# Five layer norms begun a stage early, weight rounding spread over the heads of the third attention, and a narrower sum of squares in the last attention

**Profiler page.** One profiled execution on the slowest core, in us unless ns is written; L12 is line 12 of the kernel. 1 busy time (PEld: TensorE's weight loads), 2 busy tenths in 40 slices (PEclk: granted clock), 3 DMA queues, 4 the chain that ended last, 5 costly groups with the idle time before them and its releaser, 6 DMA issues. The chain is left out here.

```text
span 3094.5 us, 44830 instructions
## 1 busy us (share of the span) xinstructions
PE 2861.9 (92%) x16417; PEld 2482.4 (80%) x16452; DVE 1972.3 (64%) x3494; ACT 1386.0 (45%) x3409; POOL 1318.5 (43%) x1177
## 2 busy tenths in 40 slices
PE   7999999999977896789999998989999999999967
PEld 6888888888765784678888886878999999999945
DVE  5777777778764787779888874344444444444453
ACT  3656556566531673234444432214444344443520
POOL 6455445545421754365555530013434444443430
PEclk9999999999987898999999999999999999999988
DMA  4122112212121002111111103100101000000000
GB/s 133 49 58 60 58 51 61 61 50 65 43 83 40 18 5 69 31 45 45 42 38 39 38 16 125 43 22 21 28 21 28 25 24 25 25 28 19 17 28 28
DMA packets 77816, 131.86 MB, mean 43 GB/s; under 512 B 10016, under 2 KB 23584, under 8 KB 77216
## 3 DMA queue, kind: packets, MB, share of 16 engines
q1 hardware_dynamic: 68096, 112.09, 12.2%
q10 hardware_dynamic: 9504, 16.91, 1.7%
HBM read 114.23 MB, written 14.75 MB: 42 GB/s over the span
## 5 line engine op out<-in xcount | busy, mean ns | idle before, releaser
L89 PE MATMUL a_pa<-a_wo,a_ot 128*128 128x512 f32 x2304 | 538.5, 391 | 10.3 <-issue 7.5
L89 PEld LDWEIGHTS a_pa<-a_wo,a_ot 128*128 128x128 f32 x2304 | 429.7, 188 | 105.9 <-issue 13.1
L362 DVE SCALAR_TENSOR_TENSOR a_nf_acc<-a_nf_t,a_nf_acc 128x512 f32<-128x512 bf16 (+1 forms) x462 | 403.1, 873 | 42.4 <-ACT a_nf_t L316 11.4
L316 ACT ACTIVATE a_nf_t<-a_nf_w,a_nf_shifts 128x512 bf16<-128x512 f32 (+1 forms) x495 | 321.7, 709 | 204.0 <-DVE a_nf_w L346 174.4
L89 PE MATMUL a_pa<-h_t,a_wqk 128*128 128x512 f32 x1536 | 373.1, 395 | 1.7 <-DVE h_t L773 1.7
L89 PEld LDWEIGHTS a_pa<-h_t,a_wqk 128*128 128x128 f32 x1536 | 281.8, 188 | 56.4 <-DVE h_t L773 1.9
L89 PE MATMUL a_pa<-a_wv,ctx_t 128*128 128x512 f32 x960 | 233.0, 399 | 29.1 <-POOL a_wv L532 15.5
L89 PE MATMUL a_pa<-ctx_t,a_wqk 128*128 128x512 f32 x960 | 226.8, 393 | 21.5 <-POOL a_wqk L1651 21.2
L89 PEld LDWEIGHTS a_pa<-a_wv,ctx_t 128*128 128x128 f32 x960 | 180.6, 191 | 66.8 <-issue 15.5
L89 PEld LDWEIGHTS a_pa<-ctx_t,a_wqk 128*128 128x128 f32 x960 | 181.2, 189 | 60.8 <-POOL a_wqk L1651 23.2
L1009 POOL TENSOR_TENSOR a_prob<-a_prob,a_inv 128x512 f32<-128x512 f32 x128 | 130.6, 1042 | 182.5 <-DVE a_inv L1375 182.5
(11 more groups left out here) (360 smaller groups left out, 5979.2 us busy)
## 6 DMA issues: line engine op xcount, KB each, us to landing
a_raw<-in_a_w SPq DMA_DIRECT2D x288, 256.0 KB, 2.6
a_nf_w<-in_nf ACTq DMA_DIRECT2D x32, 256.0 KB, 2.7
nf_rounded<-a_nf_acc ACTq DMA_DIRECT2D x32, 256.0 KB, 2.0
f_rows<-nf_rounded SPq DMA_DIRECT2D x22, 256.0 KB, 3.0
ctx_kept<-ctx_t SPq DMA_DIRECT2D x1, 4096.0 KB, 17.1
ctx_t<-ctx_kept SPq DMA_DIRECT2D x1, 4096.0 KB, 14.6
f_cols<-nf_rounded SPq DMA_DIRECT2D x11, 256.0 KB, 3.7
a_ctx_raw<-in_ctxt SPq DMA_DIRECT2D x4, 512.0 KB, 6.3
```

What stands on the lines that cost most here:

```text
L89: ins = nc.tensor.matmul(out, lhs(a), rhs(b), start=first and i == 0, stop=last and i == 2)
L316: self.nc.scalar.activation(self.t[:, m % NF4_RING, cols], self.w[:, p % 2, cols], ACT.Identity, bias=self.shifts[:, u - 2:u - 1], scale=s ...
L362: ins = nc.vector.scalar_tensor_tensor(acc, t, c, acc, inner, outer)
```

**Timings so far.**

| what | value |
|---|---|
| time, median of 3 runs | 3103.66 us |
| profiled execution, its own time | 3096.28 us |
| its span | 3094.5 us |
| TensorE busy | 2861.9 us (92%) |
| VectorE, ScalarE, GpSimd busy | 1972.3, 1386.0, 1318.5 us |
| 1400 to 1900 us (heads of stage a2): TensorE, VectorE busy | 481.42, 412.53 of 500 us |
| 2125 to 2940 us (heads of stage a3): TensorE, VectorE, ScalarE busy | 808.01, 357.15, 377.57 of 815 us |
| 2940 to 3094 us (end of a3, stage f3): TensorE busy | 106.95 of 154 us, granted clock 0.85 |

**Reference program.**

```python
def _layernorm(x, axis=-1, eps=1e-05):
    m = jnp.mean(x, axis=axis, keepdims=True)
    v = jnp.var(x, axis=axis, keepdims=True)
    return (x - m) / jnp.sqrt(v + eps)

    x = x + _L0_xattn_ref(_layernorm(x), ctx, ...)     # stage a0
    x = x + _L0_ffn_ref(_layernorm(x), ...)            # stage f0
    x = x + _L1_xattn_ref(_layernorm(x), ctx, ...)     # stage a1
    x = x + _L1_ffn_ref(_layernorm(x), ...)            # int8 product, start of stage a2
    x = x + _L2_xattn_ref(_layernorm(x), ctx, ...)     # stage a2, rotary positions, 32 heads
    x = x + _L2_ffn_ref(_layernorm(x), ...)            # stage f2, weights rounded to NF4
    x = x + _L3_xattn_ref(_layernorm(x), ctx, ...)     # stage a3, 32 heads
    x = x + _L3_ffn_ref(_layernorm(x), ...)            # stage f3

# NF4 rounding of the weights of stage f2, in blocks of 64
        absmax = jnp.max(jnp.abs(flat), axis=1, keepdims=True)
        normalized = flat / jnp.where(absmax == 0, 1.0, absmax)
        bounds = (NF4_CODE[:-1] + NF4_CODE[1:]) * 0.5
        idx = jnp.searchsorted(bounds, normalized)
        return (NF4_CODE[idx] * absmax).reshape(shape)

# stage a3
    def rms_norm(x, w):
        var = jnp.mean(jnp.square(x.astype(jnp.float32)), axis=-1, keepdims=True)
        return (x.astype(jnp.float32) * jax.lax.rsqrt(var + EPS)).astype(x.dtype) * w
    ...
    q = (latents @ Wq).reshape(bsz, q_len, HEADS, HEAD_DIM).transpose(0, 2, 1, 3)
    k = (kv @ Wk).reshape(bsz, kv_len, KV_HEADS, HEAD_DIM).transpose(0, 2, 1, 3)
    v = (kv @ Wv).reshape(bsz, kv_len, KV_HEADS, HEAD_DIM).transpose(0, 2, 1, 3)
    q = rms_norm(q, q_norm_w)
    k = rms_norm(k, k_norm_w)
    ...
    scores = jnp.einsum('bhgqd,bhkd->bhgqk', qg, k) * scale
    probs = jax.nn.softmax(scores.astype(jnp.float32), axis=-1).astype(q.dtype)
    out = jnp.einsum('bhgqk,bhkd->bhgqd', probs, v)
```

**Patch.**

- A class `CarriedNorm` takes the statistics of blocks 0 to 6 of `x` in the last additions of the stage ahead, and the variance and inverse root of blocks 0 to 3 there too; the stage itself takes block 7 and the second half. It serves stages f0, a1, f2, a3 and f3; one set of buffers and semaphores is kept for the whole program.
- In stages f0 and f3 the application of a block takes turns with the low part of an earlier one, and GpSimd's splits of weights wait until all 8 blocks are applied. In stage a1 the loads have two semaphores, and the projection weights no longer wait for the small ones.
- In stage a2, 2 units of rounding in place of 24 lie between the key projections; the heads take 6 units each for 10 heads and then 5, where it was 5 for 14 heads and then 4. The first two units of a piece run among the last of the piece ahead.
- In stage a3 ScalarE writes the squares in four instructions of 64 partitions in place of two of 128, VectorE adds the two halves of the features, and TensorE sums in four products in place of eight. Every fourth head one query projection moves ahead of the scores, and an output waits for its own half of the head's result.

```diff
+class CarriedNorm(Norm):
+
+    def __init__(self, st, space, name, half_set):
+        super().__init__(st, space, name)
+        self.own, self.half_set = st.sem(name + "own"), half_set
+
+    def take_on_vector(self, nc, b, x):
+        nc.vector.bn_stats(self.stats[:, b, :], x[:, b, :]).then_inc(self.own, 1)
+
+    def half_on_vector(self, nc, dve, g):
+
+        bs = slice(4 * g, 4 * g + 4)
+        dve.wait_ge(self.own, 8 * g + 4)
+        for b in range(4 * g, 4 * g + 4):
+            nc.vector.bn_aggr(self.mv[:, b, :], self.stats[:, b, :]).then_inc(self.own, 1)
+        dve.wait_ge(self.own, 8 * g + 8)
+        nc.vector.tensor_scalar(self.var[:, bs], self.mv[:, bs, 1], 1e-5, None, ALU.add).then_inc(self.var_ready, 1)
+
+    def half_on_gpsimd(self, nc, pool, g):
+        bs = slice(4 * g, 4 * g + 4)
+        pool.wait_ge(self.half_set, 1)
+        pool.wait_ge(self.var_ready, g + 1)
+        nc.gpsimd.tensor_tensor(self.rstd[:, bs], self.var[:, bs], self.half[:, bs], ALU.pow).then_inc(self.rstd_ready, 1)
...
+        nc, x, h, norm = self.nc, self.x, self.h, self.norm
+
+        def low(b):
+            dve.wait_ge(self.hi_done, b + 1)
+            nc.vector.tensor_tensor(self.h_t[:, LO, :, b * P:(b + 1) * P], self.tp[b % 4],
+                                    self.h_t[:, HI, :, b * P:(b + 1) * P].bitcast(F32), ALU.subtract).then_inc(self.lo_done, 1)
+
         dve.wait_ge(norm.rstd_ready, 1)
+        norm.apply(nc, 0, h[:, 0, :], x).then_inc(self.h_ready, 1)
+        norm.take_on_vector(nc, NB - 1, x)
+        norm.half_on_vector(nc, dve, 1)
+        for b in range(1, NB):
+            if b == 4:
+                dve.wait_ge(norm.rstd_ready, 2)
+            norm.apply(nc, b, h[:, b, :], x).then_inc(self.h_ready, 1)
+            if b >= 3:
+                low(b - 3)
+        for b in range(NB - 3, NB):
+            low(b)
         dve.wait_ge(self.lo_done, NB)
...
+    def units(self, start, count):
+
+        for n in range(start, start + count):
+            if not self.early:
+                if n < len(self.sizes) * NF4_UNITS:
+                    yield n // NF4_UNITS, n % NF4_UNITS
+                continue
+            if n < 2:
+                yield 0, n
+                continue
+            p, u = (n - 2) // NF4_UNITS, (n - 2) % NF4_UNITS
+            if u < 8:
+                p, u = p, u + 2
+            elif u < 10:
+                p, u = p + 1, u - 8
+            if p < len(self.sizes):
+                yield p, u
+
...
                 if p > 0:
-                    dve.wait_ge(self.done, p)
+                    dve.wait_ge(self.v_ready, p)
+                if p > 1:
+                    dve.wait_ge(self.done, p - 1)
...
                 out = tile_of(("ss", head))
-                pe.wait_ge(squared, 2 * head + 2)
-                for b in range(NB):
-                    ins = nc.tensor.matmul(out[:, b:b + 1], q2[:, b * P:(b + 1) * P], ones[:, :], start=True, stop=True)
+                pe.wait_ge(folded, head + 1)
+                for i in range(4):
+                    ins = nc.tensor.matmul(out[:, 2 * i:2 * i + 2], q2[:, 0, i * P:(i + 1) * P], sides[:, :],
+                                           start=True, stop=True)
                 ins.then_inc(a_ready, 1)
...
             def output(n, b):
+                pe.wait_ge(o_taken, 4 * n + 3 + b // 4)
...
                 transpose_weights(h, 1)
+                if h % 4 == 3 and h + 2 < H:
+                    queries(h + 2, 0)
                 if h + 1 < H:
                     scores(h + 1, 0)
                     scores(h + 1, 1)
-                if h + 2 < H:
+                if h % 4 != 3 and h + 2 < H:
                     queries(h + 2, 0)
                 transpose_weights(h, 2)
...
                 if h % 2:
                     pe.wait_ge(split_done, split_count["o", h])
-                    pe.wait_ge(o_taken, 2 * h + 2)
...
                 act.wait_ge(a_ready, made_count[key])
-                nc.scalar.activation(q2[:, cols], bank(key), ACT.Square).then_inc(squared, 1)
+                for rows in range(2):
+                    nc.scalar.activation(q2[64 * half:64 * half + 64, rows, :], bank(key)[64 * rows:64 * rows + 64, :],
+                                         ACT.Square).then_inc(squared, 1)
                 nc.scalar.activation(qt[:, HI, cols], bank(key), ACT.Copy).then_inc(q_hi, 1)
...
+            def fold_squares(head):
+                dve.wait_ge(squared, 4 * head + 4)
+                nc.vector.tensor_tensor(q2[:, 0, :], q2[:, 0, :], q2[:, 1, :], ALU.add).then_inc(folded, 1)
+
             def mean_squares(head):
                 key = ("ss", head)
                 dve.wait_ge(a_ready, made_count[key])
-                nc.vector.tensor_scalar(qms[:, :], bank(key)[:, 0:NB], P * 1e-6, None, ALU.add).then_inc(ss_ready, 1)
+                nc.vector.tensor_scalar(qms[:, :].rearrange("p (s i) -> p i s", s=2),
+                                        bank(key)[:, 0:NB].rearrange("p (i s) -> p i s", s=2), P * 1e-6, None, ALU.add
+                                        ).then_inc(ss_ready, 1)
...
+                if n == H // 2 - 1 and b > 0:
+                    dve.wait_ge(taken, taken_count["o", n, b - 1])
+                    ahead.take_on_vector(nc, b - 1, x)
+                    if b == 4:
+                        ahead.half_on_vector(nc, dve, 0)
+
+            dve.wait_ge(const_set, 4)
             dve.wait_ge(norm.rstd_ready, 1)
             for b in range(NB):
+                if b == 1:
+                    norm.take_on_vector(nc, NB - 1, x)
+                    norm.half_on_vector(nc, dve, 1)
+                if b == 4:
+                    dve.wait_ge(norm.rstd_ready, 2)
                 norm.apply(nc, b, hn[:, b, :], x).then_inc(h_ready, 1)
             for part in range(2):
                 sum_keys(0, part, 0)
...
     def side(step):
-        return (2, 1, 2) if step < 14 else (2, 0, 2)
+        return (3, 1, 2) if step < 10 else (2, 1, 2)
...
                 rotate("k", n, 1)
-            rounding.on_vector(dve, 3 * NB)
+            rounding.on_vector(dve, 2)
             for key in (("k", 4), ("k", 5), ("k", 6), ("q", 0), ("k", 7)):
...
             pool.wait_ge(loaded, 48)
+            pool.wait_ge(norm.h_ready, NB)
             nc.gpsimd.tensor_scalar(base[:, HI, :, :], raw[:, :, :], 1.0, 0.0, ALU.mult, ALU.add).then_inc(base_split, 1)
...
                     nc.vector.tensor_tensor(x[:, b, :], p_out[:, b % 2, :], x[:, b, :], ALU.add).then_inc(out_used, 1)
+                    if b > 0:
+                        dve.wait_ge(out_used, b)
+                        ahead.take_on_vector(nc, b - 1, x)
+                    if b == 4:
+                        ahead.half_on_vector(nc, dve, 0)
...
 
-            pe.wait_ge(w_split, 2)
+            pe.wait_ge(w_split, 1)
...
-            norm.stats_on_vector(nc, Steps(dve, own_norm), x)
-            for i, (dst, src) in enumerate(((w, raw_w), (wo, raw_o))):
-                dve.wait_ge(w_hi, i + 1)
-                ins = nc.vector.tensor_tensor(dst[:, LO, :], src[:, :], dst[:, HI, :].bitcast(F32), ALU.subtract)
-                if i == 0:
-                    ins.then_inc(w_split, 1)
-                else:
-                    steps.mark(ins)
+            dve.wait_ge(norm.rstd_ready, 1)
+            apply(0)
+            apply(1)
+            norm.take_on_vector(nc, NB - 1, x)
+            norm.half_on_vector(nc, dve, 1)
+            dve.wait_ge(w_hi, 1)
+            nc.vector.tensor_tensor(w[:, LO, :], raw_w[:, :], w[:, HI, :].bitcast(F32), ALU.subtract).then_inc(w_split, 1)
+            for b in range(2):
+                dve.wait_ge(hp_hi, b + 1)
+                nc.vector.tensor_tensor(hp[:, b, LO, :], hn[:, b, :], hp[:, b, HI, :].bitcast(F32), ALU.subtract
+                                        ).then_inc(hp_lo, 1)
+            dve.wait_ge(w_hi, 2)
+            steps.mark(nc.vector.tensor_tensor(wo[:, LO, :], raw_o[:, :], wo[:, HI, :].bitcast(F32), ALU.subtract))
             steps.mark(nc.vector.tensor_scalar(bhb[:, 0:2], bqk[:, 0:2], rows_of[:, 1:2], None, ALU.mult))
             steps.mark(nc.vector.tensor_scalar(bhb[:, 2:4], bqk[:, 2:4], rows_of[:, 2:3], None, ALU.mult))
             steps.wait()
             nc.vector.tensor_scalar(bqk[:, 0:2], bqk[:, 0:2], rows_of[:, 0:1], None, ALU.add).then_inc(w_split, 1)
-            dve.wait_ge(norm.rstd_ready, 1)
-            apply(0)
-            apply(1)
-            for b in range(2):
-                dve.wait_ge(hp_hi, b + 1)
-                nc.vector.tensor_tensor(hp[:, b, LO, :], hn[:, b, :], hp[:, b, HI, :].bitcast(F32), ALU.subtract
-                                        ).then_inc(hp_lo, 1)
+            dve.wait_ge(norm.rstd_ready, 2)
             dve.wait_ge(w_split, 2)
             apply(2)
             for key in tiles[0:2]:
...
+                if group == FF_GROUPS - 1 and b > 0:
+                    dve.wait_ge(d_used, d)
+                    ahead.take_on_vector(nc, b - 1, x)
```

(38 more changed lines are left out.)

212 lines of the change are left out of this document (78 added, 134 removed).

**Predicted.** TensorE, busy for 92% of the span, was taken to bound the kernel. The terms 30 + 5 + 19 - 4 + 13 + 12 + 3 - 5 gave 73 us gained, so 3031 us, with a range of 3010 to 3052 us.

**After the run.** Change in run time: -1.6%.

The changed kernel took 3054.49 us, the median of 4 runs (3044.69 to 3056.29), against 3103.32 us (3098.11 to 3105.22, 4 runs) of the kernel before: a ratio of 0.9839, with a 95% interval of 0.9815 to 0.9863. It is 49 us faster, where 73 us were forecast. The profiled execution was the fastest of its four; its span is 3042.6 us, 51.9 us shorter than that of before.

A forecast was written before the change was run, and what follows sets the result against it.

The forecast's parts named there:

- Less work for TensorE in stage a3: Stage a3: half of the 16 passes for a head's sums of squares go, 0.94 us in 32 heads, 30 us gained.
- The query projection ahead of the scores in every fourth head: Stage a3: moved ahead, together with the output by half, it takes another 5 us of short waits.
- The price on ScalarE and VectorE in stage a3: Stage a3, per head: two ScalarE instructions of about 0.60 us, one VectorE of about 0.7 us, all off the path.
- The rounding of stage a2: Stage a2: with 2 units in place of 24 between key projections, about 19 us of TensorE's 21.2 us wait go.
- the fuller heads: Stage a2: the 22 units come back in the heads, VectorE rises by some 5%, 4 us given back.
- The norm of stage f3: Stage f3: statistics and root leave the chain but for 1.3 us, applications near 0.7 us each, 13 us gained.
- The norm of stage a1: Start of stage a1: 6 us gained of TensorE's wait of 13.7 us.
- The norm of f0: Start of stage f0: 6 us gained of TensorE's wait of 10.3 us.
- of f2 and a3: Norms of stages f2 and a3: 3 us gained together.
- the tails: Ends of five stages: the statistics taken there cost about 1 us each, 5 us in all.
- The feared way to a slower kernel: Stages a2 and a3: VectorE limits or is late, TensorE idles 1.5 us more in 64 heads, 3126 us; slower: 0.02.

**Why the prediction was wrong.**

The main cause of what was measured: the kernel got 49 us faster because TensorE, which bounds it, waits less at the starts of three stages and has less work in the last attention. With the rounding alone put back between the key projections of stage a2, a wait of 21.4 us came back (2.2 us in the changed kernel) and that stage was 18.3 us longer; with the sums of squares of stage a3 alone put back, that stage was 15.1 us longer. Most of the rest is the norm of stage f3 (12.4 us) and of f0 (7.3 us), read from the two traces and not tried by putting it back. The forecast had the direction and these four places, and was 23 us too fast (3031 for 3054.49 us); stage a3 alone fell 22 us short of it, and the smaller errors nearly cancel.

- **Less work for TensorE in stage a3: the step that failed.** The step said that TensorE is busy for 808 of 815 us there, so that the 0.94 us of a head that it loses come off the end: 30 us in 32 heads. The sums did get that short (0.95 us in place of 1.84), but the time from their start to the next work fell only from 1.71 to 1.13 or 1.21 us, and the stage gained 15.1 us by the new sums. The next product writes a bank that ScalarE frees by copying the values, and ScalarE does that behind a copy that waits for TensorE's own last product. The old sums covered this chain of about 1.1 us by their length; the new ones don't. With the values copied one place earlier in 21 heads, the same work and nothing else, 21 of 27 waits vanished, the distance became 0.81 us, and the stage was 6.1 us shorter. A busy share of 99% says that an engine has not waited so far; it doesn't say that the others will be in time when it comes earlier.
- **The query projection ahead of the scores in every fourth head, forecast at a gain of 5 us together with the outputs that wait for half of a head's result: the wrong sign.** It exchanged 5.4 us of waits for the keys for 5.7 us of waits for the exponentials. Put back behind the scores alone, the stage was 2.6 us shorter (one run). The move took away what had lain between the two pairs of scores, which share their banks. The output by half was not tried alone: new sums, moved projection, outputs by half and the norm together gave 13.3 us, so that some 1 us is left for the last two.
- **The price on ScalarE and VectorE in stage a3, forecast as off the path: right in the heads, as far as it was named.** VectorE's addition of the two halves of the squares took 1.52 us as a median, not 0.7, and in the head shown still came 0.6 us ahead of the sums. It was waited for at the start of the stage alone, twice, for 2.1 us. What the forecast did not look at is the place of ScalarE's copies in its order.
- **The rounding of stage a2, forecast at 19 us less 4 for the fuller heads: the first term right, the second too large.** TensorE's wait fell from 21.2 to 2.2 us, and the stage by 18.9 us: the heads took in the 22 units, though VectorE was busy there for 545.48 of 626.9 us. The clock gave nothing to be seen: it was 0.98 in the stage before and 1.00 after, and with the rounding put back it was 0.98 again with TensorE busy for 604.93 us, against 605.25 in the changed kernel.
- **The norm of stage f3, forecast at 13 us: 12.4 us, by luck.** Statistics, root and applications gained more than was forecast: up to the first router product the stage was 13.2 us shorter although the router's two small instructions, 0.43 us before, took 6.0 us. GpSimd's splits of the weights now fall on them and no longer on the applications. With these splits held back until the router is done, the stage was another 6.4 us shorter. How many small instructions are held differs between traces of the same code: in one it was three, TensorE waited 12.5 us in place of 8.1, and the stage was 97.5 us and not 93.0. The Trainium skill, in SBUF — State Buffer, section "SBUF: two separate sides", says that VectorE and GpSimd share a pair of ports as an exclusive lock, held for a whole instruction, which a VectorE operation with two on-chip inputs takes only against a GpSimd operation that reads on-chip memory, and one in a two-port mode against any. The trace agrees: the router's copy began at 2951.33 and ended at 2955.53 us, when GpSimd's subtraction, begun at 2950.98 us, had ended at 2955.47.
- **The norm of stage a1, forecast at 6 us of a wait of 13.7 us: nothing.** Two things took it. The applications came to lie beside GpSimd's zeroing of a buffer, and the two took 7.47 us in place of 1.00. And the wait was not on the path: with the zeroing later, the first product came 3.6 us earlier and the first scores no earlier, as GpSimd stood before its masked row for a load that is issued behind ten others. That row starts 14.1 us after the stage's first work in the kernel before, 14.0 in the changed one. With that load issued first, on another queue, the stage up to the int8 statistics was 4.1 us shorter (one run). The wait of a TensorE product was read as the limit of the stage, when a second chain ended just behind it.
- **The norm of f0 at 6 us, of f2 and a3 at 3 us, and the tails at -5 us (1 us for the statistics at the end of each of five stages):** f0 gained 7.3 us. In stage f2 the first product of the gate came 1.7 us sooner (15.1 us after the stage's first work, before 16.8), bounded by the load of the rounded weights (a wait of 7.9 us, before 7.3), and the stage as a whole was 1.1 us longer, so that 2.8 us were lost behind its start. TensorE's waits for the last additions account for 1.3 us of it (2.8 us, before 1.5); the rest was not traced, and traces of the same code differ by 1.3 us in this stage. In a3 nothing was gained at the start: the first product with the normalised blocks stands 29.0 us after the stage's first work, before 28.8. The other tails were not measured by themselves. Stage a0, whose tail alone changed, ended between 899.4 and 905.0 us over the seven runs of kernels in which it is the same, so that its 1.6 us mean nothing.
- **The feared way to a slower kernel, 1.5 us more of idle time in each of 64 heads** (96 us on 3031, so 3127 and not 3126): it did not come. VectorE's addition was late twice, and the heads of a2 took in the rounding.

**What to carry to other kernels.**

Shortening the busiest engine's work pays only as far as the buffers that it goes on to write are free by then. For each piece that you shorten, look up who frees the next bank, and where that stands in the other engine's order; here one place in ScalarE's order was worth 6 us. Before the whole of a wait is booked as a gain, look for the chain that ends second: a load issued behind ten others, a bank written twice. And when VectorE's work is moved, ask what GpSimd does in the new place: the collision moved along with it here, in two stages.

**What the runs showed of the hardware.**

- Which VectorE instructions GpSimd holds up. Beside a zeroing of two tiles of 128x4096 by GpSimd (7.24 us), two scalings of 128x512 took 7.47 us, where they take 1.00 us alone. With that zeroing later, an instruction of the same kind on 128x4 fell beside it and took 2.54 us, where it takes 0.17. In the kernel before, eight statistics of 128x512 took 4.84 us beside the same zeroing, 0.6 us each, as in stage f3, where eight took 4.85 us with no such zeroing beside them:

```profile
989.54 4.84 DVE L111 BATCH_NORM_STATS2 a_space<-x 128x6 f32<-128x512 f32 x8 [1.10 <-PEq L83]
989.54 6.96 POOL L2448 MEMSET a_kd<- 128x4096 f32 x2
```

  So the statistics that were moved away had been free of the collision, and the applications that took their place were not. The Trainium skill, in VectorE: DVE Perf Modes, section "The perf-mode tier table (the rule you actually need)", gives float32 copies and scalings between on-chip buffers a doubled mode and reductions none. The scalings, which were held up, are of the first kind; that the statistics were not held up is what this trace shows of them.
- VectorE's addition of two on-chip tiles of 128x512 in the heads of stage a3 took 0.69 us at the least and 1.52 us as the median of 32. In one head it began at 2484.44 us, 0.3 us after a subtraction of GpSimd that took 1.27 us, and ended 0.55 us behind it. That the subtraction held it up is read from these times; it was not tried by itself.
- A product with one or two columns cost what its weights cost: 16 passes with weights of 128x128 and one column took 1.84 us beside weight loads of 1.87 us, 8 with two columns 0.95 us beside 0.97 us, 0.12 us a pass either way.
